# Second attention: scores of two units issued together, transposes four units behind, value products six, three factor buffers

## The chip, the cores and the metric

One core of a Trainium2 chip runs the whole kernel; the other cores are idle. The metric is device time in microseconds of one execution. The kernel before was run three times (2993.90, 3000.84 and 3002.14 us, median 3000.84). The profile is of one more execution, which took 2999.0 us.

## The reference

A two-layer gated block on x of 8 x 256 x 512 numbers, all fp32. Layer 0 is a channel attention and a mixture of 64 experts (6 chosen per token) with a shared one. Layer 1 is the attention that the change touches and a mixture of 8 experts (2 chosen). The attention of layer 1, with 32 heads of 16, 256 queries and two sets of 256 keys (x itself under a mask, and the context, whose softmax is scaled by a gate of each head):

```
q, k, v = heads(h @ Wq), heads(h @ Wk), heads(h @ Wv);  q, k = rope(q), rope(k)
w   = softmax(q @ k.T / 4 + mask)
out = w @ v
w2  = tanh(gate) * softmax(q @ heads(ctx @ Wk).T / 4)
out = (out + w2 @ heads(ctx @ Wv)) merged @ Wo
x   = x + tanh(g_xattn[1]) * out
```

## The kernel before

The kernel is written by hand: every engine has its own instruction stream, and semaphores order them. There is no scheduler; the order in the source is the order on each engine. Each engine runs its stream in order. The stages are layer 0's attention, its routing and experts, `layer1_attention` (from about 1440 to 2415 us of the span), layer 1's routing and experts.

`layer1_attention` goes over 8 batches of 32 units. A unit is two heads by 128 queries; its probabilities are two heads x 512 keys (256 of x, 256 of the context). Five PSUM tensors are in use: `score[0]` and `score[1]` (two banks each, unit i uses `score[i % 2]`), `tps` (two banks, all units), `ot` and `out` (a bank each). At step i of a batch the engines do, in this order (NP = 4, LT = 3, PV = 5):

- TensorE (L1536 to L1578): waits until the exponentials of unit i-2 are over (their scores lie in the same banks), then two score products of unit i (L1546); waits for the scaled probabilities of unit i-3 and for the copies of the transposes of unit i-4, then eight transposes of unit i-3 into `tps` (L1556, line L368 in the profile); a piece of filler work into `out` (`piece`, L1491: values of this batch's second half at steps 4 to 7, the output product of the batch before at 8 to 11, transposes of the next x at 12 and 13, projections of the next batch at 14 to 25, its values at 26 to 29, none at 30, 31 and 0 to 3); at even steps the 32 value products of the two units i-6 and i-5 (L1576).
- VectorE (L1373): masks the scores and takes their maxima (L1393, L1395); waits for the exponentials of unit i-1 and takes the reciprocal of their sums (L1403, into `share[v % 2]`); writes the negated maxima that ScalarE needs (`ntop`, L1406) and the factors of unit i-1 (`norm[v % 2]`, L1408); copies half of the transposes of unit i-3 out of PSUM (L1416); then helpers for the next batch: statistics (L1321, steps 2 and 3), normalising (L1332), a shuffle (L1342), a subtraction (L1348).
- ScalarE (L1264): copies of pieces out of PSUM (`take_turned`, `take_part`, `take_values`) and of `ot`; the other half of the transposes of unit i-3 (L1291); four exponentials with their sums (L1299) into `prob[i % 4]`; after them a rounding (`take_high`, L1236).
- GpSimd (L1169): when the factors of a unit are there, four scalings of its probabilities in place (L1174); for the next batch, products with the rotary tables (L1154, L1160, L1167) between steps 19 and 28.

The last batch has no next one: its pieces end at step 11. After it, tail steps drain the transposes and value products, and two output products follow.

SP's queue waits on `score_ready` before it loads the next batch's queries and keys, half a batch at a time.

Of the kernel before, what the change touches and what calls it, by code (L numbers as in the profile page):

```python
# [12 lines left out]
P = 128  # L13
# [941 lines left out]
def layer1_attention(nc, t, d):  # L955
# [7 lines left out]
    NM = NH // 8  # L963
    NG = NH // 4
    NP = 4
    LT = 3
    PV = LT + 2
    NPAIR = NU // 2
    NVAL = 4
# [12 lines left out]
    with ExitStack() as ctx:  # L982
# [26 lines left out]
        top = ph.sb("top", [P, 4])  # L1009
        ntop = [ph.sb(f"ntop{p}", [P, 4]) for p in range(2)]  # L1010
        total = [ph.sb(f"total{p}", [P, 4]) for p in range(2)]
        share = [ph.sb(f"share{p}", [P, 4]) for p in range(2)]
        norm = [ph.sb(f"norm{p}", [P, 4]) for p in range(2)]
        prob = [ph.sb(f"prob{p}", [P, 2, 2 * S]) for p in range(NP)]
        probt = [ph.sb(f"probt{p}", [P, 4, KT, P]) for p in range(2)]
        ots = ph.sb("ots", [P, NG // 2, S])
# [112 lines left out]
        @block.gpsimd  # L1129
        def _(pool):  # L1130
            def find_rstd(b):

                pool.wait_ge(stats_ready, b + 1)
                pool.sem_inc(pool_seen, 1)
                step = Serial(pool, pool_step, 2 * b, 2)
                step(pool.tensor_scalar(vareps[:, :], mv[:, :, 1], EPS, None, ALU.add))
                step(pool.tensor_tensor(rstd[:, :], vareps[:, :], t.minus_half[:, 0:ST], ALU.pow))
                step.close()
                pool.sem_inc(rstd_ready, 1)

            def factors(r):

                n = PARTS[r][0]
                return [rope[:, n, k, :].unsqueeze(1).to_broadcast([P, 2, S]) for k in range(2)]

            def turn_cos(b, r):

                j = ROTATED.index(r)
                pool.wait_ge(part_out, NPART * b + r + 1)
                if j >= 2:  # L1150
                    pool.wait_ge(split_ready, NPART * b + ROTATED[j - 2] + 1)
                elif b:
                    pool.wait_ge(split_ready, NPART * (b - 1) + ROTATED[j + 2] + 1)
                pool.tensor_tensor(straight[j % 2][:, :, :], raw[:, :, :], factors(r)[0], ALU.mult).then_inc(cos_ready, 1)  # L1154

            def turn_sin(b, r):

                j = ROTATED.index(r)
                pool.wait_ge(turned_ready, NROT * b + j + 1)
                pool.tensor_tensor(turned[j % 2][:, :, :], turned[j % 2][:, :, :], factors(r)[1], ALU.mult).then_inc(sin_ready, 1)  # L1160

            def turn_sum(b, r):

                j = ROTATED.index(r)
                pool.wait_ge(sin_ready, NROT * b + j + 1)
                pool.wait_ge(cos_ready, NROT * b + j + 1)
                pool.tensor_tensor(straight[j % 2][:, :, :], straight[j % 2][:, :, :], turned[j % 2][:, :, :], ALU.add).then_inc(sum_ready, 1)  # L1167

            def normalise_unit(b, u):  # L1169
                pool.wait_ge(norm_ready, b * NU + u + 1)  # L1170
                pool.sem_inc(pool_seen, 1)
                for k in range(4):
                    half = prob[u % NP][:, k % 2, (k // 2) * S:(k // 2 + 1) * S]
                    pool.tensor_scalar(half, half, norm[u % 2][:, k:k + 1], 1.0, ALU.mult, ALU.mult).then_inc(prob_ready, 1)  # L1174

            def batch(b):
                for u in range(NU):
                    normalise_unit(b, u)
                    if b == B - 1:
                        continue  # L1180
                    if u == 4:
                        find_rstd(b + 1)
                    for r in ROTATED:
                        if u == TAKE - 1 + 2 * r:
                            turn_cos(b + 1, r)
                        if u == TAKE + 2 * r:
# [12 lines left out]

        @block.scalar  # L1200
        def _(act):
# [62 lines left out]
            def step_of(b, i, first=False, last=False, tail=False):  # L1264
                w = i - PV - 1
                if w % 8 == 7 and started(b, w, first) and not (tail and w >= NU):
                    act.wait_ge(value_done, b * NPAIR + w // 2 + 1)
                    g2 = w // 8 % (NG // 2)
                    if g2 == 0 and not first:

                        act.wait_ge(x_added, ST * b)
                    act.activation(ots[:, g2, :], ot[:, 0:S], ACT.Copy).then_inc(ot_copied, 1)
                if not tail:
                    if i in (6, 8):
                        take_values(b, i // 2 - 1, out, None if first else NPAIR * b)
                    if not last:
                        if i in (13, 14):
                            take_turned(b + 1, i - 13, out[:, :])
                        if i in (28, 30):
                            take_values(b + 1, i // 2 - 14, out, NPAIR * b + NPAIR // 2)  # L1280
                        for r in range(NPART):
                            if i == TAKE + 2 * r:
                                take_part(b + 1, r, out[:, :])
                v = i - LT
                if started(b, v, first) and not (tail and v >= NU):
                    act.wait_ge(tps_ready, b * NU + v + 1)
                    g, s, pr, pair = unit(v % NU)
                    if v % 2 == 0 and started(b, v - 4, first):

                        act.wait_ge(value_done, b * NPAIR + v // 2 - 1)  # L1290
                    act.activation(probt[v // 2 % 2][:, 2 * pr + 1, :, :], tps[:, 1, :].rearrange("p (n q) -> p n q", q=P), ACT.Copy).then_inc(probt1_ready, 1)  # L1291
                if not tail:
                    act.wait_ge(top_ready, b * NU + i + 1)
                    if started(b, i - NP, first):

                        act.wait_ge(tps_ready, b * NU + i - NP + 1)
                    for k in range(4):
                        src = masked[:, i % 2, k, :] if k < 2 else score[i % 2][:, k - 2, S:2 * S]
                        act.activation(prob[i % NP][:, k % 2, (k // 2) * S:(k // 2 + 1) * S], src, ACT.Exp,  # L1299
                                       bias=ntop[i % 2][:, k:k + 1], accum_out=total[i % 2][:, k:k + 1]).then_inc(exp_ready, 1)  # L1300
                    if not last:
                        for r in range(NPART):
                            if i == TAKE + 2 * r + (3 if r in ROTATED else 2):
                                take_high(b + 1, r)
# [11 lines left out]
        def _(dve):  # L1316
# [56 lines left out]
            def step_of(b, i, step, first=False, last=False, tail=False):  # L1373
# [22 lines left out]
                v = i - 1  # L1396
                ended = started(b, v, first) and not (tail and v >= NU)
                if ended:
                    if started(b, v - 2, first):

                        dve.wait_ge(prob_ready, 4 * (U - 2))
                    dve.wait_ge(exp_ready, 4 * U)
                    step.later(dve.reciprocal(share[v % 2][:, :], total[v % 2][:, :]))  # L1403
                step.all()
                if not tail:
                    dve.tensor_scalar(ntop[i % 2][:, :], top[:, :], -1.0, None, ALU.mult).then_inc(top_ready, 1)  # L1406
                if ended:
                    dve.tensor_tensor(norm[v % 2][:, :], share[v % 2][:, :], head_gate[:, unit(v % NU)[3], :], ALU.mult).then_inc(norm_ready, 1)  # L1408
                v = i - LT
                if started(b, v, first) and not (tail and v >= NU):  # L1410
                    dve.wait_ge(tps_ready, b * NU + v + 1)
# [34 lines left out]
        def _(pe):  # L1446
# [44 lines left out]
            def piece(b, i, first, last):  # L1491
# [37 lines left out]
                if i in (0, 1, 2, 3):  # L1529
# [3 lines left out]
                        pe.wait_ge(v_ready, NVAL * (b + 1) + 1)  # L1533
                    values(i // 2, out, range(i % 2 * DC, (i % 2 + 1) * DC))

            def step_of(b, i, first=False, last=False, tail=False):  # L1536
                U = b * NU + i
                if not tail:
                    g, s, pr, pair = unit(i)
                    if i % (NU // 2) == 0:  # L1540
                        pe.wait_ge(stacked[i // (NU // 2)], 16 * 12 * (b + 1))
                    if started(b, i - 2, first):

                        pe.wait_ge(exp_ready, 4 * (U - 1))
                    for k in range(2):
                        mm = pe.matmul(score[i % 2][:, k, :], qs[64 * k:64 * k + 64, pair, s * P:(s + 1) * P], ks[64 * k:64 * k + 64, pair, :], start=True, stop=True)  # L1546
                    mm.then_inc(score_ready, 1)
                v = i - LT
                if started(b, v, first) and not (tail and v >= NU):
                    pe.wait_ge(prob_ready, 4 * (b * NU + v + 1))  # L1550
# [2 lines left out]
                        pe.wait_ge(probt0_ready, b * NU + v)  # L1553
                        pe.wait_ge(probt1_ready, b * NU + v)
                    for k in range(2):
                        mm = transposed_tile(pe, tps[:, k, :], prob[v % NP][:, k, :], t)  # L1556
                    mm.then_inc(tps_ready, 1)
                if not tail:
                    piece(b, i, first, last)
# [688 lines left out]
```

## Time and profile before

| | |
|---|---|
| median of the runs | 3000.84 us |
| profiled execution | 2999.0 us, span 2997.3 us |
| TensorE busy | 2710.7 us (90%) |
| VectorE, ScalarE, GpSimd busy | 1242.3, 1030.6, 1173.4 us |
| mean granted TensorE clock | 0.958 |
| costliest group by line | L1174, GpSimd scalings, 493.6 us in 1024 |
| transposes L368 / value products L1576 / scores L1546 in the attention | 2048, 4096 and 512 in all |

Times are microseconds from the span's start. Busy time counts a stretch once in which at least one instruction of the engine runs. Matmuls overlap, so the start of the next group tells how long a group held TensorE, and the duration shown is longer by the time that the last one takes to end. In a timeline row, a bracket gives the idle time of the engine just before, and what ended it.

### The profile page before, as it was taken

To read this page: it belongs to the slowest core of one execution; us is meant where nothing else is said; L and a number is where in the kernel's file an instruction comes from. 1 tells how busy PE (TensorE), PEld (TensorE's weight loads), DVE (VectorE), ACT (ScalarE), POOL (GpSimd) and SP (SyncE) were. 2 spreads that over 40 slices of the span, in tenths; PEclk is the share of its full clock that TensorE was granted. 3 is DMA by queue.
4 is the path that set the end of the run, shared out by engine and by line. 5 is a ranking of instruction groups with operands and counts; after the bars stand their busy time and mean duration, and the time that the engine had idled before them with its cause. 6 is when DMAs were issued, how large, how long until landed. Compare 5 with 4: busy or idle time off the path is not lost. (4 is left out here: it accounts for less than half of the span.)

```text
span 2997.3 us, 52469 instructions
## 1 busy us (share of the span) xinstructions
PE 2710.7 (90%) x15206; PEld 1854.4 (62%) x15207; DVE 1242.3 (41%) x3890; ACT 1030.6 (34%) x3134; POOL 1173.4 (39%) x1639
## 2 busy tenths in 40 slices
PE   7899979999999999996798898998988864999997
PEld 3454437777777767774566666666666561555554
DVE  6541111111111211111477767767677834343433
ACT  1220001111111111110477777777777810112211
POOL 1115702322222323232475766757657614112222
PEclk9999989999999999998899999999999965999999
DMA  7597626777777767775723615426235007354552
GB/s 260 211 419 295 242 95 191 237 232 223 225 221 222 236 198 229 220 230 141 201 75 87 145 50 124 119 59 142 77 77 141 2 2 278 119 181 160 186 186 79
DMA packets 211789, 510.66 MB, mean 170 GB/s; under 512 B 29284, under 2 KB 72548, under 8 KB 201376
## 3 DMA queue, kind: packets, MB, share of 16 engines
q1 hardware_dynamic: 153744, 361.44, 37.8%
q0 software_dynamic: 38032, 89.79, 11.7%
q10 hardware_dynamic: 19840, 57.32, 5.5%
q8 instruction: 84, 1.38, 0.2%
q14 instruction: 89, 0.73, 0.1%
HBM read 330.76 MB, written 184.52 MB: 172 GB/s over the span
## 5 line engine op out<-in xcount | busy, mean ns | idle before, releaser
L1174 POOL TENSOR_SCALAR q_prob<-q_prob,q_norm 128x256 f32<-128x256 f32 x1024 | 493.6, 500 | 339.8 <-DVE q_norm L1408 339.5
L762 POOL DMA_INDIRECT rows_added<-e_eo,e_back x129 | 200.0, 1551 | 732.5 <-DVE e_eo L862 693.4
L920 PE MATMUL e_po<-e_wd,e_h 128*128 128x512 f32 (+1 forms) x774 | 343.5, 593 | 1.2 <-issue 0.7
L905 PE MATMUL e_pg<-e_xt,e_wg 128*128 128x224 f32 (+6 forms) x1536 | 312.3, 347 | 4.4 <-DVE e_h L856 3.0
L368 PE MATMUL q_tps<-g_ident,q_prob 128*128 128x128 f32 x2048 | 280.4, 280 | 39.6 <-POOL q_prob L1174 37.7
L799 ACT ACTIVATE e_sg<-e_pg 128x192 f32<-128x192 f32 (+6 forms) x192 | 66.2, 347 | 714.3 <-PE e_pg L905 518.6
L908 PE MATMUL e_pu<-e_xt,e_wu 128*128 128x224 f32 (+6 forms) x1536 | 310.2, 345 | 0.0
L1393 DVE CUSTOM_DVE_ANT_0 q_masked<-q_score,q_mask 128x256 f32<-128x256 f32 x512 | 196.6, 421 | 246.1 <-PE q_score L1546 235.9
L905 PEld LDWEIGHTS e_pg<-e_xt,e_wg 128*128 128x128 f32 (+1 forms) x1536 | 268.3, 182 | 48.6 <-issue 33.4
L368 PEld LDWEIGHTS q_tps<-g_ident,q_prob 128*128 128x128 f32 x2048 | 221.3, 142 | 105.2 <-POOL q_prob L1174 77.1
L1299 ACT ACTIVATE q_prob<-q_masked,q_ntop 128x256 f32<-128x256 f32 x512 | 256.7, 504 | 70.5 <-DVE q_ntop L1406 68.9
L908 PEld LDWEIGHTS e_pu<-e_xt,e_wu 128*128 128x128 f32 (+1 forms) x1536 | 267.1, 182 | 13.8 <-issue 1.3
L920 PEld LDWEIGHTS e_po<-e_wd,e_h 128*128 128x128 f32 (+1 forms) x774 | 142.0, 190 | 156.8 <-issue 155.8
L856 DVE TENSOR_TENSOR e_h<-e_sg,e_pu 128x192 f32<-128x192 f32 (+6 forms) x192 | 72.0, 376 | 400.0 <-PE e_pu L908 377.0
L1299 ACT ACTIVATE q_prob<-q_score,q_ntop 128x256 f32<-128x256 f32 x512 | 232.8, 459 | 0.0
L1291 ACT ACTIVATE q_probt<-q_tps 128x512 f32<-128x512 f32 x256 | 152.3, 595 | 145.9 <-PE q_tps L368 145.8
L1416 DVE COPY q_probt<-q_tps 128x512 f32<-128x512 f32 x256 | 174.9, 683 | 2.9 <-PE q_tps L368 2.5
L1395 DVE TENSOR_REDUCE q_top<-q_score 128x2 f32<-128x512 f32 x256 | 175.6, 686 | 0.0
L1546 PE MATMUL q_score<-q_ks,q_qs 64*128 64x512 f32 x512 | 129.3, 501 | 27.0 <-ACT q_prob L1299 15.2
L2115 PE MATMUL x_po<-x_wd,x_h 128*128 128x512 f32 x296 | 132.7, 604 | 11.8 <-DVE x_h L2060 8.2
L2105 PE MATMUL x_pg<-x_xt,x_wgu 128*128 128x384 f32 (+2 forms) x480 | 138.1, 431 | 4.5 <-DVE x_up L2048 3.7
L1962 POOL DMA_INDIRECT out<-x_eo,x_token x45 | 45.2, 1004 | 243.8 <-DVE x_eo L2073 194.7
(250 smaller groups left out, 3978.9 us busy)
## 6 DMA issues: line engine op xcount, KB each, us to landing
e_wg<-in_w_gate SPq DMA_DIRECT2D x64, 704.0 KB, 4.5
e_wu<-in_w_up SPq DMA_DIRECT2D x64, 704.0 KB, 6.2
expert_slots<-z_zero SPq DMA_DIRECT2D x32, 1160.0 KB
e_xs<-expert_slots ACTq DMA_DIRECT2D x63, 580.0 KB, 7.1
e_wd<-in_w_down SPq DMA_DIRECT2D x128, 256.0 KB, 8.0
q_ks<-split SPq DMA_DIRECT2D x128, 256.0 KB, 5.6
x_wgu<-in_gate_up SPq DMA_DIRECT2D x15, 2048.0 KB, 9.0
split<-q_high SPq DMA_DIRECT2D x80, 256.0 KB, 2.6
```

The source lines that it names most:

```text
L368: mm = pe.transpose(psum[:, c * P:(c + 1) * P], src[:, c * P:(c + 1) * P], t.ident[:, :])
L762: pool.indirect_dma_start(out=d["y"], out_offset=bass.IndirectOffsetOnAxis(ap=back[p][:, s:s + 1], axis=0), in_=eo[p][:, s, :], in_offset= ...
L905: mm = pe.matmul(pg[q][0:m, 0:w], wg[p][:, c, f:f + m], xt[p][:, c, 0:w], start=(c == 0), stop=(c == DC - 1))
L908: mm = pe.matmul(pu[q][0:m, 0:w], wu[p][:, c, f:f + m], xt[p][:, c, 0:w], start=(c == 0), stop=(c == DC - 1))
L920: mm = pe.matmul(po[(CT * p + s) % 2][:, :], h[p][0:m, k, s * P:(s + 1) * P], wd[p][0:m, k, :], start=(k == 0), stop=(k == NF - 1))
L1174: pool.tensor_scalar(half, half, norm[u % 2][:, k:k + 1], 1.0, ALU.mult, ALU.mult).then_inc(prob_ready, 1)
L1291: act.activation(probt[v // 2 % 2][:, 2 * pr + 1, :, :], tps[:, 1, :].rearrange("p (n q) -> p n q", q=P), ACT.Copy).then_inc(probt1_ready, 1)
L1299: act.activation(prob[i % NP][:, k % 2, (k // 2) * S:(k // 2 + 1) * S], src, ACT.Exp, bias=ntop[i % 2][:, k:k + 1], accum_out=total[i % 2] ...
L1393: step.later(dve.tensor_tensor_reduce(out=masked[:, i % 2, k, :], in0=score[i % 2][:, k, 0:S], in1=mask[:, s, :], scale=1.0, scalar=FMIN, ...
L1395: step.later(dve.reduce_max(top[:, 2:4], score[i % 2][:, :, S:2 * S], axis=AX.X))
L1416: dve.tensor_copy(probt[v // 2 % 2][:, 2 * pr, :, :], tps[:, 0, :].rearrange("p (n q) -> p n q", q=P)).then_inc(probt0_ready, 1)
L2105: mm = pe.matmul(psum[k % 2][:, 0:m * P], wgu[p][:, c, half, k * P:(k + 1) * P], xt[p][:, c, 0:m * P], start=(c == 0), stop=(c == DC - 1))
```

## The change

Before step i (even) of TensorE the scores of unit i and of unit i+1 are both issued; odd steps issue none. LT is 4 and PV follows as 6, on all engines, so transposes, their copies and the value products come a unit later; value products then fall on odd steps. `share` and `norm` have three buffers, taken by the unit's number over all batches, and VectorE waits for the scalings of the unit three before. `prob` is indexed by that number too (the same buffers, since 32 is a multiple of 4).

```diff
-    LT = 3
+    NN = 3
+    LT = 4
     PV = LT + 2
...
-        share = [ph.sb(f"share{p}", [P, 4]) for p in range(2)]
-        norm = [ph.sb(f"norm{p}", [P, 4]) for p in range(2)]
+        share = [ph.sb(f"share{p}", [P, 4]) for p in range(NN)]
+        norm = [ph.sb(f"norm{p}", [P, 4]) for p in range(NN)]
...
-                    if started(b, v - 2, first):
-                        dve.wait_ge(prob_ready, 4 * (U - 2))
+                    if started(b, v - NN, first):
+                        dve.wait_ge(prob_ready, 4 * (U - NN))
                     dve.wait_ge(exp_ready, 4 * U)
-                    step.later(dve.reciprocal(share[v % 2][:, :], total[v % 2][:, :]))
+                    step.later(dve.reciprocal(share[(U - 1) % NN][:, :], total[v % 2][:, :]))
...
+            def scores(b, i, first):
+                g, s, pr, pair = unit(i)
+                if i % (NU // 2) == 0:
+                    pe.wait_ge(stacked[i // (NU // 2)], 16 * 12 * (b + 1))
+                if started(b, i - 2, first):
+                    pe.wait_ge(exp_ready, 4 * (b * NU + i - 1))
+                for k in range(2):
+                    mm = pe.matmul(score[i % 2][:, k, :], qs[64 * k:64 * k + 64, pair, s * P:(s + 1) * P], ks[64 * k:64 * k + 64, pair, :], start=True, stop=True)
+                mm.then_inc(score_ready, 1)
+
             def step_of(b, i, first=False, last=False, tail=False):
-                U = b * NU + i
-                if not tail:
-                    g, s, pr, pair = unit(i)
-                    if i % (NU // 2) == 0:
-                        pe.wait_ge(stacked[i // (NU // 2)], 16 * 12 * (b + 1))
-                    if started(b, i - 2, first):
-                        pe.wait_ge(exp_ready, 4 * (U - 1))
-                    for k in range(2):
-                        mm = pe.matmul(score[i % 2][:, k, :], ...)
-                    mm.then_inc(score_ready, 1)
+                if not tail and i % 2 == 0:
+                    scores(b, i, first)
+                    scores(b, i + 1, first)
                 v = i - LT
```

## Rows read from the trace of the kernel before

**Rows 1.** Busy time by stretch: stretch, length, busy (instructions), granted clock, DMA share, GB/s.
```profile
1823.14:1942.65 119.51, 108.36 (x1021) 78.40 (x1018) 85.77 (x313) 90.70 (x314) 77.89 (x142) 1.00 0.42 102
...
2305.03:2392.81 87.78, 74.67 (x832) 51.88 (x828) 70.09 (x272) 76.31 (x275) 54.25 (x119) 1.00 0.16 32
...
2192.66:2196.07 3.41, 3.41 (x11) 2.68 (x9) 2.02 (x9) 3.10 (x12) 2.34 (x6) 0.51 1.13 196
```

**Rows 2.** Waits, 1500 to 2360 us: total, times, longest.
```profile
PE q_tps L368 <- POOL q_prob L1174: 29.9, 41, 1.6
```

**Rows 3.** Timeline of TensorE, batch 3, units 16 to 18: start, duration, what.
```profile
1877.58 1.09 PE L368 MATMUL q_tps<-g_ident,q_prob 128*128 128x128 f32 x8
1878.94 2.00 PE L1453 MATMUL q_out<-q_cxt,q_wk 128*128 128x256 f32 x8 [0.27 <-ACT q_cxt_raw L1223]
1880.87 1.08 PE L1576 MATMUL q_ot<-q_probt,q_vv 128*32 128x128 f32 x32
1881.88 0.50 PE L1546 MATMUL q_score<-q_ks,q_qs 64*128 64x512 f32 x2
1882.31 1.09 PE L368 MATMUL q_tps<-g_ident,q_prob 128*128 128x128 f32 x8
1883.24 1.89 PE L1453 MATMUL q_out<-q_cxt,q_wk 128*128 128x256 f32 x8
1885.06 0.50 PE L1546 MATMUL q_score<-q_ks,q_qs 64*128 64x512 f32 x2
```

**Rows 4.** Timeline of TensorE: scores of units 5, 11, 15, 29 and the next 5.
```profile
1836.44 0.50 PE L1546 MATMUL q_score<-q_ks,q_qs 64*128 64x512 f32 x2
...
1859.73 0.50 PE L1546 MATMUL q_score<-q_ks,q_qs 64*128 64x512 f32 x2
...
1873.97 0.51 PE L1546 MATMUL q_score<-q_ks,q_qs 64*128 64x512 f32 x2
...
1931.43 0.50 PE L1546 MATMUL q_score<-q_ks,q_qs 64*128 64x512 f32 x2
...
1955.95 0.50 PE L1546 MATMUL q_score<-q_ks,q_qs 64*128 64x512 f32 x2
```

**Rows 5.** Timeline of TensorE, last batch: a light part, unit 31, the end.
```profile
2361.75 0.50 PE L1546 MATMUL q_score<-q_ks,q_qs 64*128 64x512 f32 x2
2362.26 1.06 PE L368 MATMUL q_tps<-g_ident,q_prob 128*128 128x128 f32 x8
2363.57 0.50 PE L1546 MATMUL q_score<-q_ks,q_qs 64*128 64x512 f32 x2 [0.25 <-ACT q_prob L1299]
...
2392.81 0.50 PE L1546 MATMUL q_score<-q_ks,q_qs 64*128 64x512 f32 x2
...
2401.38 2.00 PE L1576 MATMUL q_ot<-q_probt,q_vv 128*32 128x128 f32 x64
```

**Rows 6.** Timeline of ScalarE beside it.
```profile
2360.91 0.59 ACT L1291 ACTIVATE q_probt<-q_tps 128x512 f32<-128x512 f32 x1
2361.53 0.51 ACT L1299 ACTIVATE q_prob<-q_masked,q_ntop 128x256 f32<-128x256 f32 x1
...
2363.42 0.58 ACT L1291 ACTIVATE q_probt<-q_tps 128x512 f32<-128x512 f32 x1
```

**Rows 7.** Timeline of VectorE, batch 3, about unit 24.
```profile
1907.83 0.67 DVE L1406 TENSOR_SCALAR q_ntop<-q_top 128x4 f32<-128x4 f32 x1
```

**Rows 8.** Timeline of GpSimd beside it.
```profile
1907.20 1.26 POOL L1154 TENSOR_TENSOR q_straight<-q_raw,q_rope 128x512 f32<-128x512 f32 x1
```

**Rows 9.** Timeline of TensorE, first batch: units 0 and 1, and unit 7.
```profile
1466.52 1.22 PE L1546 MATMUL q_score<-q_ks,q_qs 64*128 64x512 f32 x4 [11.78 <-DMA q_ks<-split]
...
1490.74 0.50 PE L1546 MATMUL q_score<-q_ks,q_qs 64*128 64x512 f32 x2
```

**Rows 10.** Timeline of TensorE around the clock's fall at 2192.66.
```profile
2191.91 1.31 PE L368 MATMUL q_tps<-g_ident,q_prob 128*128 128x128 f32 x8 [1.60 <-POOL q_prob L1174]
2193.01 3.37 PE L1463 MATMUL q_out<-q_wv,q_xt 128*128 128x256 f32 x8
```

More of the change, by code:

```diff
@@ L1172, in normalise_unit @@
                 for k in range(4):
-                    half = prob[u % NP][:, k % 2, (k // 2) * S:(k // 2 + 1) * S]
-                    pool.tensor_scalar(half, half, norm[u % 2][:, k:k + 1], 1.0, ALU.mult, ALU.mult).then_inc(prob_ready, 1)
+                    half = prob[(b * NU + u) % NP][:, k % 2, (k // 2) * S:(k // 2 + 1) * S]
+                    pool.tensor_scalar(half, half, norm[(b * NU + u) % NN][:, k:k + 1], 1.0, ALU.mult, ALU.mult).then_inc(prob_ready, 1)
             def batch(b):
@@ L1298, in step_of @@
                         src = masked[:, i % 2, k, :] if k < 2 else score[i % 2][:, k - 2, S:2 * S]
-                        act.activation(prob[i % NP][:, k % 2, (k // 2) * S:(k // 2 + 1) * S], src, ACT.Exp,
+                        act.activation(prob[(b * NU + i) % NP][:, k % 2, (k // 2) * S:(k // 2 + 1) * S], src, ACT.Exp,
                                        bias=ntop[i % 2][:, k:k + 1], accum_out=total[i % 2][:, k:k + 1]).then_inc(exp_ready, 1)
@@ L1407, in step_of @@
                 if ended:
-                    dve.tensor_tensor(norm[v % 2][:, :], share[v % 2][:, :], head_gate[:, unit(v % NU)[3], :], ALU.mult).then_inc(norm_ready, 1)
+                    dve.tensor_tensor(norm[(U - 1) % NN][:, :], share[(U - 1) % NN][:, :], head_gate[:, unit(v % NU)[3], :], ALU.mult).then_inc(norm_ready, 1)
                 v = i - LT
@@ L1534, in piece @@
                     values(i // 2, out, range(i % 2 * DC, (i % 2 + 1) * DC))
-            def step_of(b, i, first=False, last=False, tail=False):
-                U = b * NU + i
-                if not tail:
-                    g, s, pr, pair = unit(i)
-                    if i % (NU // 2) == 0:
-                        pe.wait_ge(stacked[i // (NU // 2)], 16 * 12 * (b + 1))
-                    if started(b, i - 2, first):
-                        pe.wait_ge(exp_ready, 4 * (U - 1))
-                    for k in range(2):
-                        mm = pe.matmul(score[i % 2][:, k, :], qs[64 * k:64 * k + 64, pair, s * P:(s + 1) * P], ks[64 * k:64 * k + 64, pair, :], start=True, stop=True)
-                    mm.then_inc(score_ready, 1)
+            def scores(b, i, first):
[7 more added lines that the diff above has]
+                mm.then_inc(score_ready, 1)
+            def step_of(b, i, first=False, last=False, tail=False):
+                if not tail and i % 2 == 0:
+                    scores(b, i, first)
+                    scores(b, i + 1, first)
                 v = i - LT
@@ L1555, in step_of @@
                     for k in range(2):
-                        mm = transposed_tile(pe, tps[:, k, :], prob[v % NP][:, k, :], t)
+                        mm = transposed_tile(pe, tps[:, k, :], prob[(b * NU + v) % NP][:, k, :], t)
                     mm.then_inc(tps_ready, 1)
```

## The prediction

> **Names.** A unit is 128 queries of two heads. S(u) is its two score products, T(u) its eight transposes, V the 32 value products of two units; on ScalarE E(u) is its four exponentials and C(u) its copy of transposed probabilities; N(u) is GpSimd's four scalings. A piece is a unit's slice of filler work for TensorE (projections, values, output). A pair-step is units i and i+1, i even; "filled" if both carry a long piece, "light" if neither does (units 30, 31 and 0 to 3; in the last batch also 12 to 31).
>
> **What bounds the kernel now.** I read the busy time by stretch first. Over batch 3 of the second attention (119.5 us from unit 1 to unit 1) TensorE is busy 108.4 us, ScalarE 90.7, VectorE 85.8, GpSimd 77.9; over the last batch TensorE 74.7 of 87.8 us and ScalarE 76.3 [rows 1]. So TensorE bounds the filled part, and a chain through several engines the light part. The waits then say what TensorE's idle time is: transposes waiting for GpSimd's scalings lead (29.9 us in 41 waits), the wait that a larger distance removes [rows 2]. The timeline gives both kinds of pair-step.
>
> Filled, at units 16 and 17: between two S starts an odd unit takes 3.18 us (1881.88 to 1885.06): S 0.43, T 0.93, piece 1.82. In the even unit the transposes start at 1877.58 and are through after 0.93, at 1878.51, but the piece starts at 1878.94, held by ScalarE's copy of the part before; V starts at 1880.87 and takes 1.01 [rows 3]. That copy stands behind the exponentials in ScalarE's order, so the piece arrives too early. Without this stall of 0.43 a pair-step is 2 x 3.18 + 1.01 = 7.37 us; now it is 7.91 (1873.97 to 1931.43 is seven pair-steps in 57.5 us, the last three dearer) [rows 4].
>
> Light, in the last batch: six pair-steps lie between the S starts at 2361.75 and 2392.81, 5.18 us each [rows 5].
>
> **The change, part by part.**
>
> *Distance 4, products 6, three factor buffers.* They remove T's wait for N and a wait of VectorE's reciprocal for N. No new work: the drain after the last unit is a step longer. GpSimd has 1.84 us for N(u) beside a longer lead, so this wait should be gone.
>
> *Scores in pairs.* The order on TensorE becomes S(i), S(i+1), T(i-4), piece, T(i-3), piece, V. S(i+1) overwrites the bank of unit i-1 and so waits for E(i-1). Before, T and the first piece stood ahead of that wait; now T(i-4), both pieces, T(i-3) and V are queued behind it. On ScalarE, C(i-4) stands ahead of E(i) and needs T(i-4). This makes a loop: E(i-1), S(i+1), T(i-4), C(i-4), E(i), E(i+1).
>
> Its price in a light pair-step: from E's start to the S that waits for it 2.04 us (2361.53 to 2363.57); S to T 0.45 (2361.75 to 2362.26 is 0.51, a filled one 0.43); T's start to the copy's start 1.16 (2362.26 to 2363.42); the copy and on to E 0.62 (2360.91 to 2361.53); then E(i) and C(i-3) before E(i+1), 1.89 + 0.62 [rows 3, 5, 6]. Sum 2.04 + 0.45 + 1.16 + 0.62 + 2.51 = 6.78 us, against 5.18. TensorE's own work in it is 2 x (0.43 + 0.93) + 1.01 = 3.73 us, so TensorE waits 3 us, in a gap of about 1 us before T(i-3) (held by the copies of T(i-4)) and one of 2 us before S(i+3).
>
> In a filled pair-step the chain runs from S(i+1)'s start: 0.43 + 0.93 + 1.85 (piece) + 1.16 + 0.62 to E(i+1)'s start, 5.0 us, and 2.04 more to S(i+3): 7.0, under TensorE's 7.37. So TensorE bounds it, with 0.35 to spare, and the 0.43 stall goes: E(i-1) is over before S(i+1), and the copy of the part (0.6) and a rounding (0.6) fit beside S(i+1) and T(i-4), 1.36 us.
>
> *Where helpers crowd in.* At units 20 to 28 VectorE also shuffles (0.73) and subtracts (0.70), and GpSimd does three products of 1.27 us beside two N. The negated maxima, which E waits for, take some 0.2 us alone and 0.67 when a GpSimd product runs beside them (1907.83, inside the product begun at 1907.20) [rows 7, 8]. In the new order GpSimd's products after N(i-1) begin about 4 us after S(i+1), just where the maxima of i+1 fall (4.5). I take 7.5 us for the pair-steps at 20 and 22, 7.9 at 24 and 26 (7.4 to 8.8), 7.45 at 28. The Trainium skill (SBUF — State Buffer, its rules on the shared port pair) says that whichever of the two engines starts first holds the pair for its whole instruction and the other fully blocks; the 0.67 us agrees. With no such lock the pair-steps at 24 and 26 would be about 0.2 us shorter each, 3 us in all.
>
> *Per batch (3 stands for batches 1 to 6), from S start to S start [rows 4].* Units 5 to 11, three filled: 23.3 now, 3 x 7.37 = 22.1. Units 11 to 15: 14.2 now; new 7.36, and 7.35 for the pair-step at 12, where ScalarE's copy of the turned x (0.6) enters the loop: 14.7. Units 15 to 29: 57.5 now; 3 x 7.37 + 2 x 7.5 + 2 x 7.9 = 52.9. Units 29 to 5 of the next batch: 24.5 now (1931.43 to 1955.95); new 7.45 + 6.9 + 6.8 + 7.4 (VectorE's statistics, 1.28, delay the maxima at unit 2) = 28.5. Sum: -1.2 + 0.5 - 4.6 + 4.0 = -1.3 us a batch, -8 for six.
>
> *First batch.* Units 0 to 3 have no transposes in either order. S(7) starts at 1490.74 now, 24.2 after the first [rows 9]; new: S(5) at about +12.4, a filled pair-step at half clock in part, S(7) at +21.2: -3. Its pair-steps at 8 and 10 have no output products and are light: +2. Net -1, give or take 3.
>
> *Last batch.* Units 1 to 31 are 87.8 us now [rows 1]. New: 11 light pair-steps at 6.78 and 4 filled at 7.37: 104.1, +16.3. The drain now lasts from 2392.81 to 2401.38 + 2.00, 10.6 us [rows 5]; new: E(31) starts 4.7 us after S(31), its sums, N(31), T(31), copy and V add 2.05 + 0.5 + 1.84 + 0.2 + 1.8 + 1.0, 12.1 us: +1.5.
>
> Schedule alone: -8 - 1 + 16 + 1.5 = +9 us (bounds -1 to +20: the filled ones cannot go under 7.37, which gives at best 1 us a batch more).
>
> *TensorE's clock.* At 2192.66 the granted clock fell from 2.4 to 1.2 GHz; the stretch to 2196.07 shows 0.51 of full speed [rows 1]. Just before, TensorE had stood idle 1.60 us before the transposes at 2191.91 in the light part between two batches; eight transposes then took 1.31 us, and the piece 3.37 instead of 1.89 [rows 3, 10]. The new light pair-step idles 3 of 6.8 us, more than this. There are 32 of them: 3 in the first batch, 18 in the next six, 11 in the last. One wholly at half clock lengthens the loop by S and T, 0.4 + 0.9 = 1.3 us. None falls: 0; all fall: 42 us. I take a quarter, 10 us, nearer the low end because only parts of a pair-step would be slow and in the present light ones (5.18 us, 1.1 us idle) the clock nearly always holds.
>
> **Sum.** The profiled execution took 2999.0 us (span 2997.3). 2999.0 + 9 + 10 = 3018; the median of the runs shown is 1.8 us above it, so 3020.
>
> **Rivals.**
> 1. *The clock holds in the light pair-steps.* For it: the last batch's present ones, with gaps of 0.25 and 0.85 us, hold. Against: the fall at 2192.66. Then 3000.8 + 9 = 3010. Chance 0.17.
> 2. *The other side: the light pair-steps keep their 5.2 us, and only the filled gain counts.* It needs ScalarE to be ahead when TensorE reaches S(i+1), so that the loop isn't paid. Its place is units 29 to 5 and the last batch: without the 4.0 + 0.5 of a batch, batches 1 to 6 give -5.8 x 6 = -35, the first batch -5, the last only its four filled ones, -3: 3000.8 - 43 = 2958. It decides from about 5.9 us a light pair-step downward: 32 x 0.9 us pays back the +9 and brings 20 more than lost. Against: every link of the loop is in program order. Chance 0.08.
> 3. *GpSimd becomes the bound at units 20 to 28.* Its two N and three products are 2 x 1.84 + 3 x 1.27 = 7.5 us, and N stretches beside VectorE's helpers; with the maxima always behind a product, a pair-step stays at 8.4 to 8.9 as now. Four at +0.8 in seven batches: +22, time 3042. Chance 0.09.
> 4. *The clock falls in nearly every light pair-step.* 3010 + 32 x 1.2 = 3048. Chance 0.09.
> 5. *Nothing to measure: gain and loss cancel.* A little more in the filled, a little less in the light steps: 3003. Chance 0.12.
>
> **The numbers.** Forecast 3020 with 0.45. Within 0.3% (9 us) is what can't be told from no change. Faster is rival 2 with half a per cent of others: 0.09. Same takes rival 5 and a third of rival 1: 0.18. Slower 0.73. The range goes from 2999 to 3046.
>
> **What would show it.** Right: T's wait for GpSimd's scalings is gone from the list of waits; S waits for ScalarE's exponentials about 2 us in each light pair-step, 6.8 us from pair to pair in the last batch; filled ones at 7.4; the copy of a part no longer holds a piece; batch 3's cycle near 118; the last batch over 100 us; the granted clock below 1.00 between batches and in the last. Wrong: light pair-steps near 5.2, filled ones above 7.9, or the last batch under 95 us.

## The result, and the profile after

The changed kernel takes 3010.07 us (median of 15 runs, 3000.32 to 3015.14) against 2998.65 us (15 runs, 2986.51 to 3005.22) for the kernel before on the same chip: a ratio of 1.004 with a 95% interval of 1.0029 to 1.0052. It is 0.4% slower. The forecast was 3020, with a range of 2999 to 3046.

The profiled executions took 3012.12 us (span 3010.4) and 2999.0 us (span 2997.3), so there are 13.1 us of span to place. The first scores start 1.2 us earlier than before; the attention, from there to the end of the last value products, is longer by 8.8 us (945.7 against 936.9); what follows is longer by 5.5 us (599.4 against 593.9). That last part isn't touched by the change and lay between 593.9 and 599.4 us in all the profiles of this study, so I read nothing into it.

First the windows: stretch, length, then busy time and instructions of TensorE, its weight loads, VectorE, ScalarE and GpSimd, the granted clock, DMA share and GB/s. They are batch 3 and the last batch from unit 1 to unit 31.

```profile
1816.33:1935.72 119.39, 106.34 (x1016) 80.61 (x1017) 92.16 (x312) 90.91 (x314) 77.92 (x143) 0.97 0.41 100
2292.07:2396.30 104.23, 81.49 (x830) 58.54 (x830) 72.16 (x275) 77.09 (x278) 55.29 (x121) 0.90 0.16 32
```

Batch 3 is as long as it was (119.4 against 119.5 us), at a clock of 0.97 rather than 1.00, and the last batch grew from 87.8 to 104.2 us at 0.90 rather than 1.00 [rows 1]. Then TensorE's waits from 1500 to 2360 us (total, times, longest).

```profile
PE q_score L1546 <- ACT q_prob L1300: 61.4, 59, 2.2
...
PE q_tps L368 <- POOL q_prob L1175: 8.9, 9, 1.4
```

The transposes' wait for GpSimd fell from 29.9 us in 41 waits to 8.9 in 9 [rows 2] (from 37.7 in 51 to 13.5 in 13 over the whole attention), and a larger wait of the scores for ScalarE's exponentials has come. Where it sits is seen in TensorE's timeline (start, duration, what) over one light pair-step of the last batch.

```profile
2383.07 0.51 PE L1546 MATMUL q_score<-q_ks,q_qs 64*128 64x512 f32 x2 [1.71 <-ACT q_prob L1300]
2383.50 1.09 PE L368 MATMUL q_tps<-g_ident,q_prob 128*128 128x128 f32 x8
2385.43 1.06 PE L368 MATMUL q_tps<-g_ident,q_prob 128*128 128x128 f32 x8 [0.83 <-DVE q_probt L1417]
2386.42 1.08 PE L1581 MATMUL q_ot<-q_probt,q_vv 128*32 128x128 f32 x32
2387.43 0.50 PE L1546 MATMUL q_score<-q_ks,q_qs 64*128 64x512 f32 x2
2389.68 0.51 PE L1546 MATMUL q_score<-q_ks,q_qs 64*128 64x512 f32 x2 [1.75 <-ACT q_prob L1300]
```

From S(i+1) to S(i+3) it is 6.61 us. S(i+2) goes out at 2387.43, and S(i+3) then stands 1.75 us for E(i+1), with T, V and everything else behind it. A filled pair-step in batch 3 looks so:

```profile
1875.04 0.74 PE L1546 MATMUL q_score<-q_ks,q_qs 64*128 64x512 f32 x4
1875.72 1.09 PE L368 MATMUL q_tps<-g_ident,q_prob 128*128 128x128 f32 x8
1876.65 1.89 PE L1454 MATMUL q_out<-q_cxt,q_wk 128*128 128x256 f32 x8
1878.38 1.04 PE L368 MATMUL q_tps<-g_ident,q_prob 128*128 128x128 f32 x8
1879.25 1.89 PE L1454 MATMUL q_out<-q_cxt,q_wk 128*128 128x256 f32 x8
1881.07 1.08 PE L1581 MATMUL q_ot<-q_probt,q_vv 128*32 128x128 f32 x32
1882.08 0.73 PE L1546 MATMUL q_score<-q_ks,q_qs 64*128 64x512 f32 x4
```

Nothing waits; it is 7.04 us, where the kernel before took 7.91. The stall of 0.43 us is gone, and three groups hold TensorE for less time than in [rows 3]: the two S 0.68 us together, not 2 x 0.43, the first piece, with transposes right behind it, 1.73 rather than 1.82, and T(i-3) 0.87 rather than 0.93.

And the clock. At 1829.5 us, while S(5) waits, the granted clock falls from 2.4 to 1.2 GHz until 1836.3. First the window (columns as above), then the timeline:

```profile
1829.50:1836.30 6.80, 6.25 (x20) 5.00 (x21) 3.79 (x17) 2.98 (x12) 2.70 (x7) 0.50 0.44 80
...
1830.05 0.80 PE L1546 MATMUL q_score<-q_ks,q_qs 64*128 64x512 f32 x2 [2.23 <-ACT q_prob L1300]
1830.78 1.97 PE L368 MATMUL q_tps<-g_ident,q_prob 128*128 128x128 f32 x8
1832.54 3.62 PE L1464 MATMUL q_out<-q_wv,q_xt 128*128 128x256 f32 x8
```

The fall comes inside an idle stretch of 2.23 us; the transposes then take 1.97 us and the piece 3.62, where the filled pair-step above shows 1.09 and 1.89. The attention shows 14 such falls where the kernel before shows two (at 2192.6, the one of [rows 10], and at 2301.8).

### The profile page after: what moved, and what is told of

Its sections match the earlier page's. It is cut to its first block and busy times, and to the rows that moved or that the text cites. A ratio compares the mean times of both kernels' runs of the same rounds, so it can differ in the third digit from the quotient of the medians.

```text
span 3010.4 us, 52469 instructions
## 1 busy us (share of the span) xinstructions
PE 2699.2 (90%) x15206; PEld 1868.9 (62%) x15207; DVE 1287.7 (43%) x3890; ACT 1031.9 (34%) x3134; POOL 1174.4 (39%) x1639
## 3 DMA queue, kind: packets, MB, share of 16 engines
q1 hardware_dynamic: 153744, 361.44, 37.7%
## 5 line engine op out<-in xcount | busy, mean ns | idle before, releaser
L368 PE MATMUL q_tps<-g_ident,q_prob 128*128 128x128 f32 x2048 | 287.0, 285 | 38.0 <-DVE q_probt L1417 24.5
L368 PEld LDWEIGHTS q_tps<-g_ident,q_prob 128*128 128x128 f32 x2048 | 234.9, 145 | 104.5 <-POOL q_prob L1175 62.0
L1546 PE MATMUL q_score<-q_ks,q_qs 64*128 64x512 f32 x512 | 118.2, 494 | 90.0 <-ACT q_prob L1300 78.2
L1581 PE MATMUL q_ot<-q_probt,q_vv 128*32 128x128 f32 x4096 | 143.8, 283 | 0.0
L842 DVE COPY e_weight<-e_xs 128x2 f32 (+2 forms) x64 | 10.8, 169 | 309.6 <-issue 299.0
```

Of the source, the lines that this page charges most:

```text
L368: mm = pe.transpose(psum[:, c * P:(c + 1) * P], src[:, c * P:(c + 1) * P], t.ident[:, :])
```

## Experiments

Each time is the median of its runs; each ratio is to the kernel before, run beside it on the same chip (2999.89, 2998.26 and 3000.99 us in the three groups of runs: the first four, the next four, the last three). Diffs are against the changed kernel unless another is named.

### Is it the pairs or the distances?

**pairs_only**: pairs, with the old distances.

```diff
-    LT = 4
+    LT = 3
     PV = LT + 2
```

> Pairs of scores, but the distance put back to 3 and 5 (three factor buffers kept). Theory (the loop E(i-1), S(i+1), T(i-4), C(i-4), E(i), E(i+1) sets the light pair-steps, and no GpSimd scaling is on it): the distance is worth nothing once scores come in pairs; light pair-steps stay at 6.6 us, filled at 7.0, time within 6 us of the changed kernel's 3010. Rival (the distance is what gives the filled pair-steps their 7.0 us): T(i-2) then waits for N(i-2), filled ones go above 7.4 and the time to 3030 or more.

Measured: 3074.57 us, 1.0241 (1.0224 to 1.0258). The theory missed by 65 us. The rival's sizes came (above 3030, filled steps above 7.4), but not its reason: T waits for GpSimd 1.6 us in the whole attention. At products five behind, V stands between the pair's two T:

```profile
1903.96 0.50 PE L1546 MATMUL q_score<-q_ks,q_qs 64*128 64x512 f32 x2
1904.87 0.50 PE L1546 MATMUL q_score<-q_ks,q_qs 64*128 64x512 f32 x2 [0.41 <-ACT q_prob L1300]
1905.31 1.09 PE L368 MATMUL q_tps<-g_ident,q_prob 128*128 128x128 f32 x8
1906.23 1.89 PE L1454 MATMUL q_out<-q_cxt,q_wk 128*128 128x256 f32 x8
1908.06 1.08 PE L1581 MATMUL q_ot<-q_probt,q_vv 128*32 128x128 f32 x32
1909.07 1.09 PE L368 MATMUL q_tps<-g_ident,q_prob 128*128 128x128 f32 x8
```

V adds its 1.01 us to the loop through S(i+1), T, piece, T, copy, E(i+1) that the prediction put at 7.0 us: S(i+1) now waits 0.41 us in a filled pair-step too, and that takes 7.86 us. Less V that is a loop of 6.85 us (7.0 by the prediction); in the changed kernel it lies just under TensorE's own 7.04. The light pair-steps didn't stay at 6.6 either: in the last batch they are 6.61 to 9.03 us, and the granted clock is at 1.2 GHz for 105 us of the attention against 61 in the changed kernel.

**distance_only**: the distances and three factor buffers, S one by one.

```diff
-                if not tail and i % 2 == 0:
+                if not tail:
                     scores(b, i, first)
-                    scores(b, i + 1, first)
```

> Distance 4 and 6 with three factor buffers, scores issued one unit at a time as before. Theory: the waits of transposes for GpSimd's scalings go; light pair-steps are set by ScalarE alone, 2 x (1.89 + 0.62) = 5.0 us against 5.18; filled ones keep the stall of the copy of a part and stay at 7.9; the wait of 1.6 us at the transposes of unit 4's step goes in each batch, and with it the clock's falls: 2.5 us a batch and 2 us in the last, about 2980. Rival (all of the gain in filled pair-steps comes from the distance, pairs only cost): filled at 7.0 to 7.4, the time under 2950.

Measured: 2967.0 us, 0.989 (0.9874 to 0.9907), between the theory's 2980 and the rival's 2950, with light pair-steps of 5.17 us and filled ones of 7.37, as the rival had it, not 7.9:

```profile
1878.98 0.50 PE L1546 MATMUL q_score<-q_ks,q_qs 64*128 64x512 f32 x2
1879.41 1.09 PE L368 MATMUL q_tps<-g_ident,q_prob 128*128 128x128 f32 x8
1880.34 1.89 PE L1454 MATMUL q_out<-q_xt,q_wq 128*128 128x256 f32 x8
1882.16 0.50 PE L1546 MATMUL q_score<-q_ks,q_qs 64*128 64x512 f32 x2
...
1885.34 1.08 PE L1580 MATMUL q_ot<-q_probt,q_vv 128*32 128x128 f32 x32
1886.35 0.49 PE L1546 MATMUL q_score<-q_ks,q_qs 64*128 64x512 f32 x2
```

This is the 2 x 3.18 + 1.01 us of the prediction, without pairs. The piece's stall behind ScalarE's copy (0.43 us by the prediction) [rows 3] is gone by the distances alone. The change is thus a gain of 33 us by the distances and a loss of 43 by the pairs on top of them (at the old distances the pairs cost 75). Nor is the gain that of the wait named first in the prediction. T waits longer for GpSimd here than before; over the whole attention, 1463 to 2366 us here and 1472 to 2404 before:

```profile
PE q_tps L368 <- POOL q_prob L1175: 58.1, 69, 1.4
...
PE q_tps L368 <- POOL q_prob L1174: 37.7, 51, 1.6
```

**products_at_even**: distance_only with V one unit earlier.

```diff
     LT = 4
-    PV = LT + 2
+    PV = LT + 1
```

> The distance alone (scores one by one), with value products 5 units behind and not 6, so that they fall on even steps as in the kernel before; transposes stay at distance 4. Theory (the stall of 0.43 us in a filled pair-step goes because V now stands between the second half of a part and the next part's first matmul, and gives ScalarE's copy 1.01 us more): filled pair-steps go back to 7.9, 0.5 x 9 in seven batches, the time to about 2967 + 33 = 3000. Rival (it goes because transposes are four units behind and no longer wait): filled stay at 7.37, the time within 5 us of 2967.

Measured: 2999.85 us, 1.0007 (0.9996 to 1.0018), filled pair-steps at 7.91 us, batch 3 at 119.5. It hit. The stall is back:

```profile
1882.80 1.09 PE L368 MATMUL q_tps<-g_ident,q_prob 128*128 128x128 f32 x8
1884.16 1.99 PE L1454 MATMUL q_out<-q_xt,q_wq 128*128 128x256 f32 x8 [0.27 <-ACT q_cxt_raw L1224]
1886.08 1.08 PE L1580 MATMUL q_ot<-q_probt,q_vv 128*32 128x128 f32 x32
```

With V at even units the transposes' distance is worth nothing. The 33 us come with V one unit later: at odd units it stands between the second half of a part and the next part's first piece, and gives ScalarE the microsecond that its copy of the part needs; at even units it stands between the halves, where no one uses it. No run has V at odd units with transposes three behind, so it isn't shown that the 33 us need nothing of the distance 4.

### Is the light pair-step the loop of the prediction?

**transposes_first**: T(i-4) ahead of S(i+1), all else kept.

```diff
                 if not tail and i % 2 == 0:
                     scores(b, i, first)
-                    scores(b, i + 1, first)
                 (T(i-4) is issued here)
+                if not tail and i % 2 == 0:
+                    scores(b, i + 1, first)
```

> The changed kernel with one thing moved: S(i+1) is issued behind T(i-4) and not ahead of it. Theory (the loop is closed by T(i-4) standing behind S(i+1)): the loop opens, light pair-steps fall from 6.6 to about 5.1 us, the granted clock stays at full speed in the last batch; filled ones stay near 7.0 to 7.2 (the two scores no longer follow each other directly, 0.2 us more). 24 light pair-steps at 1.5, 8 more in the last batch at 1.5 and some 3 us a batch of lost clock: 3010 - 36 - 12 - 15, about 2947 us. Rival (light pair-steps are set by another wait, VectorE's maxima or GpSimd's scalings): they stay above 6 us and the time above 2990.

Measured: 2969.74 us, 0.9892 (0.9875 to 0.9908).

```profile
2341.49 0.49 PE L1546 MATMUL q_score<-q_ks,q_qs 64*128 64x512 f32 x2
2342.00 1.06 PE L368 MATMUL q_tps<-g_ident,q_prob 128*128 128x128 f32 x8
2343.32 0.50 PE L1546 MATMUL q_score<-q_ks,q_qs 64*128 64x512 f32 x2 [0.25 <-ACT q_prob L1300]
2344.65 1.06 PE L368 MATMUL q_tps<-g_ident,q_prob 128*128 128x128 f32 x8 [0.83 <-POOL q_prob L1175]
2345.64 1.08 PE L1582 MATMUL q_ot<-q_probt,q_vv 128*32 128x128 f32 x32
2346.65 0.50 PE L1546 MATMUL q_score<-q_ks,q_qs 64*128 64x512 f32 x2
```

The light pair-step is back at 5.17 us by moving eight transposes ahead of one wait: the loop is shown. The time is 23 us over the 2947 expected, as the filled pair-step is 7.42 us, not 7.0 to 7.2: only two S with nothing between them have the 0.68.

### The clock's share

**busy_gap**: eight transposes of the identity, whose result nothing reads, in front of S(i+1) in the light pair-steps at units 0 and 2, and from 14 on in the last batch.

```diff
                     scores(b, i, first)
+                    if i in (0, 2) or last and i >= 14:
+                        ...
+                        for k in range(8):
+                            pe.transpose(out[:, k % DC * P:(k % DC + 1) * P], t.ident[:, :], t.ident[:, :])
                     scores(b, i + 1, first)
```

> The changed kernel with eight transposes of the identity into the free bank `out`, unused by anything, between S(i) and S(i+1) in the light pair-steps at 0 and 2 of each batch and from 14 on in the last: 0.93 us of work inside a gap of 1.75 us. Theory (the granted clock falls because TensorE idles in the light pair-steps, and it costs where the fall reaches into the filled pair-step at unit 4, 10.2 us there against 7.0): the falls of batches 1 to 7 become rare, pair-step 4 goes to 7.0 to 7.5, light ones stay at 6.6; 7 x 3 us less, 2987 to 2992. Rival (the fall has another cause, or costs nothing): same falls, 3010 or more.

Measured: 3009.05 us (10 runs), 1.0031 (1.0020 to 1.0043), against 3010 for the changed kernel. In the last batch the added work fits its gap:

```profile
2365.47 1.09 PE L1558 MATMUL q_out<-g_ident 128*128 128x128 f32 x8
2367.30 0.50 PE L1546 MATMUL q_score<-q_ks,q_qs 64*128 64x512 f32 x2 [0.73 <-ACT q_prob L1300]
```

The clock held there, in units 14 to 30, and each pair-step was 6.61 us. The attention shows seven falls in place of 14: at unit 5 it still fell in four of the seven later batches, where S(5) waits 1.75 to 2.24 us behind no filler. Where it held, the interval between two V there was 9.53 us; where it fell, 10.7 to 12.6 in this and the changed kernel. The profiled execution is 7.6 us shorter than the changed kernel's, 4.1 of them in the attention; the medians of the runs differ by 1 us, though the granted clock averages 0.953 over this kernel's runs and 0.946 over the other's. So the expectation missed, and what the clock costs in the median isn't settled: the filler may cost some of what it gives back.

### A version with the gain alone

**pairs_where_filled**: pairs only in units 4 to 29 (4 to 11 in the last batch).

```diff
-                if not tail and i % 2 == 0:
+                paired = 4 <= i < (12 if last else 30)
+                if not tail and (i % 2 == 0 or not paired):
                     scores(b, i, first)
-                    scores(b, i + 1, first)
+                    if paired:
+                        scores(b, i + 1, first)
```

> Distance 4 and 6; scores in pairs only at the steps with a piece (4 to 29, in the last batch 4 to 11), one by one at 30, 31, 0 to 3 and in the rest of the last batch. Theory (pairs shorten a filled pair-step from 7.37 to 7.02 us and lengthen a light one from 5.17 to 6.62): both gains at once; eight filled pair-steps without crowding in eight batches at 0.35 each, 22 us below the 2967 of the distance alone, about 2947. Rival (the gain of a pair in a filled pair-step comes from the longer lead that its light ones build up, or is lost where the order changes over): 2960 to 2970.

Measured: 2975.51 us, 0.9913 (0.9892 to 0.9934). Both expectations missed, the gain of 22 us and the rival's 2960 to 2970. It is no faster than distance_only (0.989, the intervals overlap), though filled pair-steps are 7.02 us and light ones 5.17. The edge costs it: S(5) is queued ahead of T(0) and waits for E(3), which is late after light steps, so from S(4) to S(6) it is 9.5 us against 8.3 with single S, and 11.2 in the two batches where the clock falls there. It falls nine times in this attention, against four in that of distance_only.

### GpSimd's products and the negated maxima

At units 24 to 28 the changed kernel's pair-steps take 8.3 us. There VectorE's negated maxima, 512 numbers, are as long as the GpSimd product that starts with them:

```profile
1921.94 1.30 DVE L1407 TENSOR_SCALAR q_ntop<-q_top 128x4 f32<-128x4 f32 x1
...
1921.94 1.27 POOL L1161 TENSOR_TENSOR q_turned<-q_turned,q_rope 128x512 f32<-128x512 f32 x1
```

At 1929.97, with no product beside them, they take 0.17 us. Pair-steps are counted here from S(i+1) to S(i+3), as in the prediction.

**maxima_by_reduce**: the same numbers from another operation of VectorE.

```diff
-dve.tensor_scalar(ntop[i % 2][:, :], top[:, :], -1.0, None, ALU.mult)
+dve.tensor_reduce(ntop[i % 2][:, :], top[:, :].unsqueeze(2), axis=AX.X, op=ALU.max, negate=True)
```

> The changed kernel with the negated maxima written by a reduction over one element with its sign turned, in place of a multiplication by -1. Theory (the pair-steps at units 24 to 28 take 8.33 us because the multiplication, 0.17 us alone, waits up to 1.30 us for a GpSimd product to end, and a reduction doesn't): they go to 7.0 to 7.5, 3 x 1.0 in seven batches, 20 us less, about 2990. The factors' product may still wait; only GpSimd's scalings stand behind it. Rival (the instruction waits whatever its kind, or GpSimd's own 7.5 us of work sets these pair-steps): they stay at 8.0 or more, the time above 3003.

Measured: 2996.09 us (10 runs), 0.9991 (0.9978 to 1.0004), 14 us less than the changed kernel. VectorE, and GpSimd beside it:

```profile
1913.62 0.16 DVE L1407 TENSOR_REDUCE q_ntop<-q_top 128x4 f32<-128x4 f32 x1
1913.69 1.28 DVE L1409 TENSOR_TENSOR q_norm<-q_share,q_head_gate 128x4 f32<-128x4 f32 x1
...
1913.69 1.26 POOL L1161 TENSOR_TENSOR q_turned<-q_turned,q_rope 128x512 f32<-128x512 f32 x1
```

The reduction takes 0.16 us in all 256 units, 63 of them beside such a product; the product of two tiles of four columns behind it still takes 1.28 us, as long as GpSimd's product that starts with it. The Trainium skill (SBUF — State Buffer, "Who interferes with whom") says that a tensor_scalar can take the port pair it shares with GpSimd, that a tensor_tensor with both inputs in SBUF contends with GpSimd's reads, and that a reduction on trn2 never contends. By that rule this swap is the cure, and the trace agrees: 0.16 us against up to 1.30. The pair-steps at 24, 26 and 28 went from 8.33 each to 8.2, 8.0 and 7.4, the one at 20 from 7.5 to 7.1 and at 22 from 7.2 to 7.0. That is 1.9 us a batch and accounts for the 14 us; three steps at 7.0 to 7.5 were expected, and only the one at 28 got there.

**distance_and_reduce**: distance_only with this edit.

> Distance 4 and 6 with scores one by one, and the negated maxima by a reduction. Theory (the reduction's gain belongs to the GpSimd products, not to pairs): the same 14 us as it gave the changed kernel, 2967 - 14 = 2953; pair-steps at 24 to 28 go from 8.34 to 8.0 us. Rival (it only made up for what pairs cost there): 2962 to 2970.

Measured: 2960.43 us, 0.9861 (0.9844 to 0.9877); 7 us less than distance_only, where the theory had 14 and the rival none. From S(i) to S(i+2), with single S, the steps at 24, 26 and 28 went from 7.60, 8.35 and 8.40 us to 7.41, 7.89 and 8.09, 0.96 us a batch. Why the same swap is worth half as much in this order isn't shown.

**short_products**: distance_and_reduce with GpSimd's products on 2 of 256 columns; the kernel leaves the rotation out.

```diff
-straight[j % 2][:, :, :], raw[:, :, :], factors(r)[0]
+straight[j % 2][:, :, 0:2], raw[:, :, 0:2], factors(r)[0][:, :, 0:2]
```

> The one by one kernel with the reduction, and GpSimd's twelve rotary products of a batch (cos, sin, sum) done on two of 256 columns: the rotation is left out. Theory (with the maxima out of the way GpSimd's own work, two scalings and three products, 7.5 to 8 us, sets the pair-steps at 24 to 28): they fall from 8.0 to 7.37, TensorE's own; seven batches x 3 x 0.65 = 14 us under it, about 2939. Rival (VectorE's shuffle and subtraction or ScalarE's copies set them): they stay at 7.8 or more.

Measured: 2958.57 us, 0.986 (0.984 to 0.988). The steps at 24, 26 and 28 are 7.41, 7.69 and 7.47 us, from 7.41, 7.89 and 8.09: 0.8 us a batch of the 1.3 that they stood above 7.37. So GpSimd's products are most of what made them dear in this order, but that is some 6 us and not the 14 expected, and the median moved by 2 us, which the two runs don't tell from nothing.

**two_factors**: two factor buffers in place of three.

```diff
-    NN = 3
+    NN = 2
```

> The changed kernel with two factor buffers in place of three: VectorE's reciprocal waits for the scalings of the unit two before. Theory (the third buffer is worth little: the waits of the reciprocal before were 0.18 us each, and not on the loop): within 5 us of 3010. Rival (with pairs the reciprocal comes so early that it must wait for the scalings, and the negated maxima stand behind it): light pair-steps above 6.8 us and the time above 3020.

Measured: 3015.46 us, 1.0051 (1.0034 to 1.0069), 5 us over the changed kernel, with intervals that overlap. The filled pair-steps are the same, and the clock falls as often (14 times) but for longer, 78 us against 61; the third buffer itself shows no effect on a filled step.

### The best version

**pairs_from_six**: pairs_where_filled with the reduction and another range.

```diff
-                paired = 4 <= i < (12 if last else 30)
+                paired = 6 <= i < (12 if last else 24)
```

> The same with pairs of scores at units 6 to 23 (in the last batch 6 to 11) alone. Theory (a pair takes 7.37 to 7.02 us where the pair-step before it is filled too, and costs 1.2 us at unit 4, where E(3) comes late): nine pair-steps of 0.35 less in seven batches, less what the pair-step at 12 costs (ScalarE's copy of the turned x in the loop, up to 0.8): 15 us under the one by one kernel, 2938. Rival (the pairs' 0.35 is given back at each change of order): within 5 us of the one by one kernel, 2950 or more.

Measured: 2946.83 us, 0.9823 (0.9804 to 0.9842), 1.8% faster than the kernel before. Filled pair-steps are 7.02 us, light ones 5.17, from S(4) to S(6) it is 8.33, and a batch takes 111.8 (113 to 113.5 where the clock falls in it). It is 13.6 us under distance_and_reduce, where 15 were expected. Pairs in units 6 to 23 bring 0.4% over distance_and_reduce (0.9823 against 0.9861), without touching a light step.

## Why the prediction was right, and where not

It was right in direction and range, and in naming the last batch as what decides. Of its terms, several were off and cancelled, so that 3010 lies as near to 3020 as it does is in part luck. Step by step, from the first S to the last V of the profiled execution:

| part | before | after | change | predicted |
|---|---|---|---|---|
| first batch, S(0) to the next S(1) | 117.6 | 116.1 | -1.5 | -1 |
| six batches, S(1) to S(1) | 720.9 | 710.7 | -10.2 | -8 |
| last batch, S(1) to S(31) | 87.8 | 104.2 | +16.4 | +16.3 |
| drain after S(31) | 10.6 | 14.7 | +4.1 | +1.5 |
| clock, on top | | | (inside) | +10 |

The 1.8 us that the forecast added for the median above the profiled execution came out of three runs; over 15 the kernel before has its median 0.35 us below. The parts sum to +8.8 against +9 + 10: the schedule's sum is met only with the clock inside it, the last batch's +16.4 too. Batch 3 shows how. Its schedule was to take 118.2 us and took 119.4, of which 3.1 are the clock's, in the pair-step at unit 4 (10.15 us, where the others are 7.02). The other -2.0 are -2.7 for the eight filled pair-steps at 4 to 18, -0.3 for the one at 22, -0.8 for the light ones, and +1.7 for units 24 to 28.

- **The light pair-step**, 6.61 us against 6.78: right within 0.17 us, as a loop through S, T, C and E, with S waiting 1.75 us (predicted about 2). transposes_first shows it.
- **The filled pair-step**, 7.02 against 7.37: mis-sized. The claim that the filled ones "cannot go under 7.37" took S twice at 0.43, pieces at 1.82 and T at 0.93; issued together the two S hold TensorE 0.66 to 0.68 us, the piece ahead of T(i-3) 1.73 and T(i-3) 0.87. pairs_where_filled and pairs_from_six have the same 7.02, transposes_first without adjacent S 7.42. That is 8 x 0.33 = 2.7 us a batch. The pair-step at unit 12, put at 7.35 with its copy in the loop, was 7.0 like the rest.
- **The stall of the filled step** goes, as forecast, but the prediction laid it to the pairs: the copy was to fit beside S(i+1) and T(i-4). distance_only and products_at_even show that, with single S, it goes with V's place. Whether the pairs at the old distances would have ended it too stays open, as pairs_only has a longer wait in its place.
- **The distance** was credited with the end of T's wait for N. It is short in the changed kernel, but in distance_only it is longer than before (58.1 us against 37.7) at a time 33 us shorter. It wasn't what the distances bring.
- **Units 24 to 28**, 8.3 us against 7.9, 7.9 and 7.45: mis-sized by about 1.7 us a batch. The negated maxima took up to 1.30 us, not 0.67, when GpSimd's product starts with them; a reduction gave back 1.4 us of these three steps' 25.0. The price of those at 24 and 26 was inside its bounds (7.4 to 8.8).
- **The clock.** It does fall, 14 times. But the prediction priced it in the light pair-steps, a quarter of them at 1.3 us. In those a fall costs little, as TensorE waits for ScalarE anyway. A light pair-step of the last batch with a fall in it:

```profile
2356.25 0.51 PE L1546 MATMUL q_score<-q_ks,q_qs 64*128 64x512 f32 x2 [1.75 <-ACT q_prob L1300]
...
2358.61 1.94 PE L368 MATMUL q_tps<-g_ident,q_prob 128*128 128x128 f32 x8 [0.83 <-DVE q_probt L1417]
2360.48 1.80 PE L1581 MATMUL q_ot<-q_probt,q_vv 128*32 128x128 f32 x32
2362.22 0.50 PE L1546 MATMUL q_score<-q_ks,q_qs 64*128 64x512 f32 x2
2363.12 0.50 PE L1546 MATMUL q_score<-q_ks,q_qs 64*128 64x512 f32 x2 [0.41 <-ACT q_prob L1300]
```

T(i-3) and V take 0.88 and 0.72 us longer here than in the light step shown above, and S(i+3) waits 0.41 us in place of 1.75: the pair-step is 6.87 us, 0.26 more. What costs is a fall that reaches into the first filled pair-step, at units 4 and 5, up to 3 us each. From the intervals between V about there, less the smallest seen (22.8 us over three), I estimate 14 us over seven places, and 1 for the four falls in the first and the last batch's light steps, less 3 for the two falls that the kernel before had: about +12. Then the schedule alone would be about -3 (8.8 - 12), rather than +9: this is where the forecast was 10 us or so too high, and the clock's +10 had about the right size for another reason. Both are estimates; busy_gap, meant to measure the clock's part, didn't settle it.

- **The drain**, +4.1 against +1.5: mis-sized. I took T(31) as the only one late. TensorE's timeline after S(31):

```profile
2396.30 0.50 PE L1546 MATMUL q_score<-q_ks,q_qs 64*128 64x512 f32 x2 [1.75 <-ACT q_prob L1300]
2401.59 1.06 PE L368 MATMUL q_tps<-g_ident,q_prob 128*128 128x128 f32 x8 [0.87 <-POOL q_prob L1175]
2404.04 1.06 PE L368 MATMUL q_tps<-g_ident,q_prob 128*128 128x128 f32 x8 [1.39 <-POOL q_prob L1175]
2409.02 2.00 PE L1581 MATMUL q_ot<-q_probt,q_vv 128*32 128x128 f32 x64
```

T(28) waits 0.87 us and T(29) 1.39 for GpSimd's scalings, which nothing covers once the scores have ended.

Of the rivals, the first (3010, the clock holds) has the measured time and not the mechanism: the clock didn't hold. The light pair-steps didn't keep 5.2 us. The third came in part: three pair-steps stayed at 8.3 us (8.4 to 8.9 by its text) with the maxima behind a product, for 1.7 us a batch over the forecast and not the 3.2 that its 22 us need. That GpSimd's own work would be the bound there was tested with single S alone, where short_products moved the time by 2 us. The fourth didn't come, with 14 falls in 32 light pair-steps and the gaps between them.

## What to carry to other kernels

Pull a waiting instruction forward only past work that does not feed what it waits for: here S(i+1) waits for ScalarE, and T, which ScalarE's next exponentials stand behind, was queued after it. The gain of such a change can often be had apart from its loss, so try the distance, the order and the range of units each alone; the two halves here were -33 and +43 us, and a range of units for the pairs, chosen with the edges in mind, gave the best version. When distances are changed together, look at which neighbours each group of instructions gets: with single scores, the place of the value products at odd units did all that could be seen of the distances.

## What the runs showed of the hardware

- Four score products of 64 rows and 512 columns in a row hold TensorE 0.66 to 0.68 us (the changed kernel), against 0.43 for two followed by transposes (distance_only).
- VectorE's operation on 128x4 numbers is as long as the GpSimd product that starts with it if it is a tensor_scalar (up to 1.30 us, 0.17 alone) or a product of two tiles (1.28, 0.15 alone); as a reduction it is 0.16 us beside a product and alone (maxima_by_reduce).
- In the changed kernel TensorE had an idle stretch of 1.75 to 2.24 us before 12 of the 14 falls of the granted clock to 1.2 GHz, and one of 1.3 to 1.5 before the other two. Not every such stretch brings a fall, as nearly all of its 32 light pair-steps have one, and shorter ones can: at 2301.8 in the kernel before the clock fell behind 0.59 and 0.70 us. Eight more transposes in each gap of units 14 to 30 kept it up there in the profile of busy_gap.
